# Score operands loaded in 8 KB pieces, and a buffer of its own for each split q and k tile

### What is the reference?

```python
def attn(x, w_qkv, w_proj, b_proj, rel_bias_table):
    qkv = (x @ w_qkv.T).reshape(B, N, 3, H, D)
    q, k, v = (jnp.transpose(qkv, (2, 0, 3, 1, 4))[i] for i in range(3))
    scores = jnp.einsum('bhqd,bhkd->bhqk', q, k) * D ** -0.5 + compute_bias(N, N, rel_bias_table)
    out = jnp.einsum('bhqk,bhkd->bhqd', softmax(scores), v)
    return merge_heads(out) @ w_proj.T + b_proj

x = layernorm(x + attn(x, ...))
x = layernorm(x + xattn(x, ctx, ctx))   # softmax(q k / sqrt(256)) v, with no projections
x = layernorm(x + ffn(x, ...))          # expert = argmax(x @ centroids.T)
```

### Which lines change?

The channels of q and k are put in another order by permuting the columns of the weights on the host: within 64 rows, by dimension and then by head, so that the four heads of one dimension lie next to each other in scratch (4 x 2 KB = 8 KB). Cross-attention's operands are permuted alike, by x, `ctxT`, `w_proj` and `b_proj`, and `add_x2` reads x1 back with a stride. The rows of `kst` and `qst` are ordered by dimension, then part. For each half of the partitions and each operand there are now two loads, one of 32 rows and one of 16, 8 in all instead of 12, with the same bytes. The four projections of a batch get a buffer of split parts each, in memory (`w_hi0`) that the experts use later, and a semaphore each for their stores.

```diff
--- before.py
+++ after.py
@@ -86,6 +86,12 @@
 def rank_of(h):
 
     return SLOTS * (h % 2) + h // 2
+
+
+def mixed_channels():
+
+
+    return np.arange(C).reshape(PAIRS, SLOTS // PAIRS, 2, D).transpose(0, 2, 3, 1).reshape(C)
 
 
 def wait(eng, s, value, passed=None):
@@ -140,7 +146,8 @@
         okay_one = sb("okay_one", [1, 1])
         redo = sb("redo", [1, 1], I32)
         four = split[:].rearrange("p (i s n) -> p i s n", i=4, s=2)
-        parts, xparts = [four[:, 0], four[:, 1]], [four[:, 2], four[:, 3]]
+        spare = w_hi0.rearrange("p m (i s n) -> p (m i) s n", s=2, n=N)
+        parts, xparts = [spare[:, i] for i in range(4)], [four[:, 2], four[:, 3]]
 
         cnat = xT[:].rearrange("p d n -> p (d n)").rearrange("p (c n) -> p c n", c=NC)
         x1_in = ctxT[:].rearrange("p d n -> p (d n)").rearrange("p (c n) -> p c n", c=NC)
@@ -197,7 +204,7 @@
         ld_strip = [sem("ld_strip0"), sem("ld_strip1")]
         qk_mm, qk_hi, qk_lo, v_mm, v_nat, v_ready = (sem(n) for n in (
             "qk_mm", "qk_hi", "qk_lo", "v_mm", "v_nat", "v_ready"))
-        st_parts = [sem("st_q"), sem("st_k")]
+        st_parts = [sem(f"st_parts{i}") for i in range(4)]
         ld_pair = [sem(f"ld_pair{i}") for i in range(PAIRS)]
         scored, biased, exped, summed, ot_read, on_ready = (sem(n) for n in (
             "scored", "biased", "exped", "summed", "ot_read", "on_ready"))
@@ -226,7 +233,7 @@
         halted, fresh = [ctx.enter_context(nc.semaphore(f"halted{i}")) for i in range(4)], ctx.enter_context(nc.semaphore("fresh"))
 
         LATER, REST = 8 * 16, 5 * 16
-        PAIR_LOADS = 12 * 16
+        PAIR_LOADS = 8 * 16
         BLOCKS = G * NC
         UNITS = 4 * BLOCKS
         DSTEPS = 4 + NC
@@ -274,26 +281,27 @@
                 wait(sp, ld_pair[i // 2], PAIR_LOADS * (b - 1))
                 wait(sp, qk_lo, 4 * b + i + 1)
                 sp.dma_start(qkp[b % 2, i % 2, :, P * (i // 2):P * (i // 2) + P].rearrange("s p n -> p s n"),
-                             parts[i % 2].bitcast(F32)).then_inc(st_parts[i % 2], 16)
+                             parts[i].bitcast(F32)).then_inc(st_parts[i], 16)
 
             def load_pair(n, pair):
 
                 wait(sp, scored, UNITS * (n - 1) + 32 * (pair + 1))
                 if n < B:
-                    for s in st_parts:
-                        wait(sp, s, 16 * (2 * n + pair + 1))
+                    for s in st_parts[2 * pair:2 * pair + 2]:
+                        sp.wait_ge(s, 16 * (n + 1))
                     k_from, q_from = qkp[n % 2, 1], qkp[n % 2, 0]
                 else:
                     sp.wait_ge(st_ctx, 32 * (n - B + 1))
                     sp.wait_ge(st_xp[pair], 16 * (n - B + 1))
                     k_from, q_from = scratch["ctx_parts"][n - B], scratch["x1_parts"][n - B]
                 some = slice(SLOTS // 2 * pair, SLOTS // 2 * (pair + 1))
-                for src, dst, order in ((k_from, kst, (0, 1, 0)), (q_from, qst, (0, 0, 1))):
-                    for r, part in enumerate(order):
-                        two = src[part, P * pair:P * pair + P].rearrange("(i s d) n -> s d i n", s=2, d=D)
-                        for half in range(2):
-                            row = HALF * half + D * r
-                            sp.dma_start(dst[row:row + D, some, :].bitcast(F32), two[half]).then_inc(ld_pair[pair], 16)
+                for half in range(2):
+                    for src, dst in ((k_from, kst), (q_from, qst)):
+                        row, at = HALF * half, P * pair + HALF * half
+                        each = src[:, at:at + HALF].rearrange("t (d s) n -> d t (s n)", d=D)
+                        two = each if dst is kst else bass.AP(each.tensor, each[:, 0].offset, [each.ap[0], [0, 2], each.ap[2]])
+                        sp.dma_start(dst[row:row + 2 * D, some, :].bitcast(F32), two).then_inc(ld_pair[pair], 16)
+                        sp.dma_start(dst[row + 2 * D:row + 3 * D, some, :].bitcast(F32), each[:, 0 if dst is kst else 1]).then_inc(ld_pair[pair], 16)
 
             def store_ctx(b):
                 sp.wait_ge(ctx_split, b + 1)
@@ -694,8 +702,8 @@
 
             def high_qk(b, i):
                 act.wait_ge(qk_mm, 4 * b + i + 1)
-                wait(act, st_parts[i % 2], 16 * (2 * b + i // 2))
-                nc.scalar.activation(parts[i % 2][:, 0, :], ms[i % 2][:], ACT.Copy).then_inc(qk_hi, 1)
+                wait(act, st_parts[i], 16 * b)
+                nc.scalar.activation(parts[i][:, 0, :], ms[i % 2][:], ACT.Copy).then_inc(qk_hi, 1)
 
             def keep_v(b, i):
                 act.wait_ge(v_mm, 2 * b + i + 1)
@@ -810,7 +818,7 @@
 
             def low_qk(b, i):
                 dve.wait_ge(qk_hi, 4 * b + i + 1)
-                nc.vector.tensor_tensor(parts[i % 2][:, 1, :], ms[i % 2][:], parts[i % 2][:, 0, :].bitcast(F32),
+                nc.vector.tensor_tensor(parts[i][:, 1, :], ms[i % 2][:], parts[i][:, 0, :].bitcast(F32),
                                         ALU.subtract).then_inc(qk_lo, 1)
 
             def low_x1(b, i):
@@ -853,11 +861,11 @@
                     dve.wait_ge(have_x1, B)
                 for g in range(G):
 
-                    at = P * (g // 2) + D * (g % 2)
-                    cols = slice(C // G * g, C // G * (g + 1))
-                    last = nc.vector.tensor_tensor(xr[:, t, cols].rearrange("p (h d) -> p h d", d=D),
-                                                   ms[t % 2][:, P * (g // 2):P * (g // 2) + P].rearrange("p (h f) -> p h f", f=32)[:, :, at % P:at % P + D],
-                                                   x1_in[:, t, cols].rearrange("p (h d) -> p h d", d=D), ALU.add)
+                    at, pair = D * (g % 2), slice(P * (g // 2), P * (g // 2) + P)
+                    cols, some = slice(C // G * g, C // G * (g + 1)), slice(2 * (g % 2), 2 * (g % 2) + 2)
+                    last = nc.vector.tensor_tensor(xr[:, t, cols].rearrange("p (s h d) -> p s h d", h=2, d=D),
+                                                   ms[t % 2][:, pair].rearrange("p (s h f) -> p s h f", s=2, f=32)[:, :, :, at:at + D],
+                                                   x1_in[:, t, pair].rearrange("p (h d s) -> p s h d", h=2, d=D)[:, some], ALU.add)
                 last.then_inc(added, 1)
                 dve.wait_ge(added, NC * c + t + 1)
                 nc.vector.bn_stats(stats[:, t, :], xr[:, t, :]).then_inc(c_stat, 1)
@@ -932,6 +940,8 @@
                 m = step % 2
                 if step < 2:
                     dve.wait_ge(ld_w0, 32)
+                    for s in st_parts:
+                        dve.wait_ge(s, 16 * B)
                     nc.vector.tensor_copy(w_hi0[:, m, :], raw0[:, m, :]).then_inc(w0_hi_ready, 1)
                 else:
                     dve.wait_ge(w0_hi_ready, m + 1)
@@ -1782,12 +1792,12 @@
 
     w_proj = a["L0_attn_w_proj"].T.reshape(PAIRS, 2, 4, D, C).transpose(0, 2, 1, 3, 4)
     chunks = lambda v: v.reshape(E, -1, P).transpose(0, 2, 1)
-    ranked = sorted(range(H), key=rank_of)
+    ranked, mixed = sorted(range(H), key=rank_of), mixed_channels()
     w1 = a["L0_ffn_w1"].transpose(0, 2, 1).reshape(E, DC, P, F).transpose(0, 2, 1, 3).reshape(E, P, W_COLS)
     w2 = a["L0_ffn_w2"].transpose(0, 2, 1).reshape(E, FC, P, C).transpose(0, 2, 1, 3).reshape(E, P, W_COLS)
     return dict(
-        x=a["x"], ctx=a["ctx_1024"], xT=a["x"].transpose(0, 2, 1), ctxT=a["ctx_1024"].transpose(0, 2, 1),
-        w_qkvT=a["L0_attn_w_qkv"].T, w_projT=w_proj.reshape(PAIRS, P, C), b_proj=a["L0_attn_b_proj"],
+        x=a["x"][..., mixed], ctx=a["ctx_1024"], xT=a["x"].transpose(0, 2, 1), ctxT=a["ctx_1024"].transpose(0, 2, 1)[:, mixed],
+        w_qkvT=a["L0_attn_w_qkv"].T[:, np.concatenate([mixed, C + mixed, np.arange(2 * C, 3 * C)])], w_projT=w_proj.reshape(PAIRS, P, C)[..., mixed], b_proj=a["L0_attn_b_proj"][mixed],
         table=a["L0_attn_rel_bias_table"][:, ranked], centroidsT=a["L0_ffn_centroids"].T, w_all=np.stack([w1, w2], axis=2),
         params=np.concatenate([chunks(a[n]) for n in ("L0_ffn_ln_g", "L0_ffn_ln_b", "L0_ffn_b1", "L0_ffn_b2")], axis=2))
```

### Where does the old version spend its time?

How to read it: one execution, slowest core, us unless ns; L and a number is a source line. 1 busy time by engine, 2 the same in 40 slices (tenths; PEclk the granted TensorE clock), 3 DMA queues, 4 the chain that set the end, 5 groups by cost and what they waited for, 6 DMA issues and landing times. The chain is left out here.

```text
span 1129.3 us, 17448 instructions
## 1 busy us (share of the span) xinstructions
PE 972.1 (86%) x5213; PEld 514.7 (46%) x5213; DVE 667.4 (59%) x1762; ACT 771.5 (68%) x1456; POOL 319.6 (28%) x311
## 2 busy tenths in 40 slices
PE   7089999998989899999999999996089888898891
PEld 2023333333433343333333333333089878898790
DVE  4056766666767677734444555465357766686672
ACT  2067767676767677889888987892068777767770
POOL 2021030211111111100220221021314666666664
PEclk8589998989899998999999998996589998898995
DMA  7968877768685957679668965740143433343351
GB/s 226 166 244 134 191 179 173 181 160 203 134 228 108 243 105 176 114 148 258 114 119 127 166 123 88 129 94 20 51 165 112 164 102 111 118 152 120 108 178 41
DMA packets 93728, 162.92 MB, mean 144 GB/s; under 512 B 18447, under 2 KB 41806, under 8 KB 89742
## 3 DMA queue, kind: packets, MB, share of 16 engines
q1 hardware_dynamic: 88592, 152.78, 57.7%
q0 software_dynamic: 5056, 9.20, 2.9%
HBM read 116.41 MB, written 49.54 MB: 147 GB/s over the span
## 5 line engine op out<-in xcount | busy, mean ns | idle before, releaser
L693 ACT ACTIVATE probs<-sc 128x512 f32<-128x512 f32 x1024 | 528.9, 608 | 136.7 <-DVE sc L778 102.0
L474 PE MATMUL sc<-qst,kst 57*128 57x512 f32 (+1 forms) x1024 | 272.0, 482 | 37.9 <-ACT probs L693 21.8
L778 DVE TENSOR_TENSOR sc<-sc,strip 128x308 f32<-128x308 f32 (+1 forms) x512 | 193.6, 430 | 98.5 <-PE sc L474 96.6
L474 PEld LDWEIGHTS sc<-qst,kst 57*128 57x128 f32 (+1 forms) x1024 | 120.8, 190 | 230.2 <-ACT probs L693 181.8
L486 PE MATMUL ot<-probs,vals 128*32 128x512 f32 x1600 | 224.2, 634 | 0.0
L1694 POOL DMA_INDIRECT f_rows<-s_x,f_get_ids x45 | 106.4, 2365 | 36.1 <-issue 24.3
L507 PE MATMUL ms<-xT,w_qkv 128*128 128x512 f32 x128 | 68.7, 666 | 22.3 <-DMA xT<-in_xT 19.4
L1552 ACT ACTIVATE f_h<-f_h_ps,f_par 128x384 f32<-128x384 f32 x104 | 64.3, 619 | 25.5 <-PE f_h_ps L1471 25.4
L1632 DVE TENSOR_TENSOR f_h_lo<-f_h,f_h_hi 128x384 fp32r<-128x384 f32 x104 | 56.9, 547 | 27.3 <-ACT f_h_hi L1553 26.9
L1170 POOL TENSOR_SCALAR veps<-mv_self 128x4 f32<-128x4 f32 x8 | 1.9, 232 | 229.3 <-DVE mv_self L836 229.3
L1553 ACT ACTIVATE f_h_hi<-f_h_ps,f_par 128x384 fp32r<-128x384 f32 x104 | 64.7, 622 | 0.0
(11 more groups left out here) (155 smaller groups left out, 1578.9 us busy)
## 6 DMA issues: line engine op xcount, KB each, us to landing
s_qk<-split SPq DMA_DIRECT2D x32, 512.0 KB, 4.8
strip<-in_w_all SPq DMA_DIRECT2D x16, 1024.0 KB, 12.6
f_raw<-in_w_all SPq DMA_DIRECT2D x14, 1024.0 KB
kst<-s_qk SPq DMA_DIRECT2D x96, 128.0 KB, 4.3
qst<-s_qk SPq DMA_DIRECT2D x96, 128.0 KB, 6.9
kst<-s_ctx_parts SPq DMA_DIRECT2D x96, 128.0 KB, 6.6
qst<-s_x_parts SPq DMA_DIRECT2D x96, 128.0 KB, 8.4
s_x_parts<-split SPq DMA_DIRECT2D x16, 512.0 KB, 8.8
```

Source lines behind the costliest of these rows:

```text
L474: nc.tensor.matmul(sc[j][:], kst[at:at + rows, i, P * c:P * c + P], qst[at:at + rows, i, :], start=True, stop=True).then_inc(scored, 1)
L693: nc.scalar.activation(probs[:, k % KEPT, j, :], sc[j][:], ACT.Exp, scale=scale).then_inc(exped, 1)
L778: nc.vector.tensor_tensor(sc[j][:, lo:hi], sc[j][:, lo:hi], band_backwards(rank_of(4 * g + j), at, hi - lo), ALU.add).then_inc(biased, 1)
```

### How long did it take before?

| | |
|---|---|
| time, median of 3 runs | 1135.42 us (1131.54 to 1135.56) |
| the profiled execution's own time | 1131.16 us |
| its span | 1129.3 us |
| busy PE / ACT / DVE / POOL | 972.1 / 771.5 / 667.4 / 319.6 us |
| granted TensorE clock, mean | 0.915 |
| first / last start of a score matmul | 40.0 / 768.0 us |
| DMA packets, MB | 93728, 162.92 |

### What happened to the run time?

The edit saved 3.3% of the run time.

| | before | changed |
|---|---|---|
| median, first series | 1134.77 us (1131.54 to 1135.56) | 1096.97 us (1093.88 to 1101.15) |
| ratio, 95% interval | | 0.9674 (0.9637 to 0.9712) |
| span of the profiled execution | 1129.3 us | 1099.3 us |
| first / last score | 40.0 / 768.0 us | 41.9 / 736.8 us |
| DMA packets, MB | 93728, 162.92 | 73247, 162.91 |

A forecast was written before the change was run, and what follows sets the result against it. The prediction took self-attention to be held by a ring of score banks that ScalarE's store waits stop. Its terms, 28 + 8 + 2 + 3 = 41 us less 4 us, gave 1098 us, range 1080 to 1115.

The forecast's parts named there:

- Its mechanism: Self-attention: ScalarE waits for split q or k stores because two buffers serve four projections; four buffers remove this 34 us wait.
- the stops: Self-attention: of ScalarE's 34 us of store waits about 28 us is gained, since TensorE works off queued projections meanwhile.
- the slow clock after them: Self-attention: a slow stretch over 12 us costs TensorE 3.4 us; half of it in five batches gives 8 us.
- waits on VectorE's band additions: Self-attention: 4 us taken off the gain for waits that were hidden behind the stop.
- Somewhat faster loads: Pair loads: longer pieces over up to 32 partitions land somewhat faster, 2 us from cross-attention and 3 us in the opening.
- strongest risk: Cross loads and opening: pieces spread badly, pairs land 4 us later, adding about 60 us, 1160 us; chance of slower 0.06.
- Cross-attention, predicted 2 us: Cross-attention, where scores wait 10.6 us for x1 operands: faster loads gain 2 us.
- The opening, predicted 3 us: Opening, where the next xT load queues behind both pairs, 19.4 us of waiting: faster loads gain 3 us.
- the critical ring: Self-attention: the ring of score banks that TensorE, ScalarE and VectorE hand each other, so a stop of one stops all.

The follow-up runs named there:

- the first comparison: Four buffers with the old loads, and the changed kernel, each against the kernel before in a different series: ratios 0.972 and 0.9674.
- the later comparison: Unaltered changed kernel beside four buffers with the old loads, on one chip, against the kernel before: 1092.7 us (0.9672) and 1101.09 us (0.9746).

### Why was the prediction right, and where its terms were off?

The prediction was 1098 us (1080 to 1115), faster with 0.90; measured were 1096.97 us. Its mechanism held. That it came within 1 us is in part luck, since the terms of its sum were off by up to 12 us and made up for one another.

**The main cause.** Before, ScalarE could not write the high part of the third projection of a batch until the store of the first had left their common buffer. SyncE issued that store behind the loads of a pair and three other transfers, and it landed about 6 us too late in each batch: 31.0 us in five waits between 150 and 430 us. With a buffer for each projection this wait is gone, and that alone, with the old loads kept, took the kernel to 0.972 of its time (1096.72 us against 1129.57): 33 of the some 38 us. A self-attention batch went from 54.46 to 48.63 us.

**The size of that term.** The prediction counted 28 us for the stops, 8 us for the slow clock after them, and took off 4 us for waits on VectorE's band additions, 32 us in all. Measured: 5 batches x 5.8 us = 29 us, and 1.2 us in the first batch with a stop (51.4 us before, 50.2 after), 30 us. The net was right within 2 us, and each of its three parts was off. TensorE was idle for 19.1 us of the five batches before and for 2.9 us of them after. So the stops themselves gave back 16 us and not 28, because TensorE worked off queued matmuls for a good part of each. The matmuls of these batches took 253.2 us of busy time before and 240.4 us after, 13 us less and not 8, with the mean granted clock up from 0.94 to 1.00 (0.50 is its 1.2 GHz level, 1.00 its 2.4 GHz level). After each of the five stops a window of 4 us stood at 0.50. ScalarE's waits for the band additions did not grow by 4 us, they fell from 51.5 to 47.0 us. This division is read from the records, in which the ends of matmuls are modelled; no run kept the stops and held the clock up. Two single cases agree that the slow clock costs time of its own. In a kernel with one shorter wait put back, a stop of 1.76 us, with a clock of 0.62 after it, made its batch 2.4 us longer, 1.6 us of it in busy time. In one execution of the changed kernel the clock fell to 0.65 with no stop of ScalarE, and that batch had 1.1 us more of busy time than in the other execution. The Trainium skill, page "TensorE: Matmul & The Clock Gate", section "HAM oscillation — how this bites in real kernels", describes such a loop, in which each wait for a DMA lets the clock fall and the next work starts slow; the trace before agrees, with a stretch at 0.50 after each of the five stops.

**Somewhat faster loads.** The prediction expected the longer pieces to land somewhat faster, and named as its strongest risk that they spread badly and land later. In stretches of 4 us inside the loads they move 153 to 172 GB/s against 137 to 139, and a pair takes 12.1 us from its first issue to its last landing against 13.1 us: faster by 1 us, not slower by 4, so that risk did not occur. They are still far from the 400 GB/s of the stores, and no run here shows what holds them. The Trainium skill, page "DMA: Bandwidth & Descriptors", section "Bandwidth", gives 138 GB/s for a transfer of 64 KB and 341 GB/s for 1 MB, from HBM to all 128 partitions by another issue path; loads of 128 to 256 KB into 16 or 32 partitions stayed at 137 to 172 GB/s here, so that size alone does not tell their rate.

**Cross-attention, predicted 2 us.** The loads brought about 4 us there: the weight loads of the scores waited 3.4 us for x1 operands instead of 10.1, the score matmuls themselves not at all instead of 4.7 us, and the stage was 4.0 us shorter on average over seven profiled executions, whose spread is larger (326.9 to 332.3 us against 329.0 to 334.8). The prediction had read the 10.6 us of the weight loads before as the wait of the scores, which stood idle for 5.2 us. By the timed runs of one chip the changed kernel beat four buffers alone by 0.74% (0.9672 against 0.9746), 8 us; in the first comparison it was 5 us, with overlapping intervals.

**The opening, predicted 3 us.** This step was wrong. The wait for the next xT load was 19.4 to 20.0 us in three profiles with the old loads and 18.4 to 20.2 us in four with the new, and the second `xnat` load came at 108.2 to 108.8 us with the old loads and at 107.4 to 110.8 us with the new: no gain that can be seen. From 44 to 52 us the core moved 148 to 163 GB/s with the new loads and 135 to 145 GB/s with the old, and SyncE issues the xT load behind six others. Why nothing of that reached the xT load is not shown.

**What the sum left out.** The two parts are not additive. The new loads alone, with two buffers, made the kernel 13 us faster (1116.59 us against 1129.57, ratio 0.9861), in part because they let the late store land earlier: each wait was 1.5 us shorter, and five batches took 8.9 us less. Four buffers alone brought 33 us. Together they bring about 38 us (1134.77 - 1096.97, and 1130.44 - 1092.70 in the later comparison) and not 46. Most of what the loads can do in self-attention is inside what the buffers do.

**Where the 38 us lie.** The profiled execution before had a span of 1129.3 us, and two of the changed kernel had 1099.3 and 1090.8 us. Against the faster of the two, 38.5 us are gained: 30.7 us up to the second context load of cross-attention (433.47 against 402.76 us), 7.6 us from there to the last score (334.5 against 326.9 us), and 0.2 us in the experts (361.3 against 361.1 us). Against the slower they are 30.0 us: 29.0, 2.2 and a loss of 1.2 us. The self-attention part is steady, and the rest varies between executions of one kernel as much as it gains.

### What carries over to other kernels?

When an engine that feeds the critical ring waits for a store to leave a buffer, give each producer in the batch its own buffer before making the transfers faster: here that removed 31 us of waiting outright, while faster loads only shortened each wait from 6.2 to 4.7 us. Price such a stop by the length of the batch around it, not by the wait alone. Then split that length by the busiest engine's own records: here 31.0 us of ScalarE's waiting were 16 us of idleness and 13 us of slower matmuls on TensorE. Two remedies for one wait must be tried each alone, since their gains are not to be added.

### What did the runs show of the hardware?

- The granted clock separates stops that look alike: in one execution a stop of 1.23 us left it at 1.00 and one of 1.76 us was followed by 0.62, and their batches took 49.25 and 51.61 us. The five long stops of the kernel before (5.75 to 6.52 us) were each followed by a window at 0.50. A stop of 3.32 us in the kernel before (ScalarE's, at 118 us) was followed by windows at 1.00, so the length of ScalarE's stop alone does not decide it: TensorE was busy for 3.64 us of the four after 118 us there, and for 3.17 us of the four before the fall to 0.62.
- The clock also fell without a long wait. In one execution of the changed kernel it was 0.92 and 0.65 from 244 to 252 us, where ScalarE waited for no store and TensorE had been busy for 3.55 us of the first four, and the batch took 49.59 us against 48.52 us in another execution.
- Pieces of 8 KB instead of 2 KB, partly into 32 partitions instead of 16 and with 20481 fewer packets in all, raised the rate of the loads only from 137-139 to 153-172 GB/s in stretches of 4 us, at much the same share of the DMA engines (1.00 to 1.08). Whether the longer pieces or the wider loads did it is not shown.
